# Largest values over partitions by TensorE and VectorE in place of GpSimd, with other places for loads, clearing and one split

## The edit

The `partition_all_reduce` calls go, eight for the weights and the context and one for the two biases. In their place TensorE multiplies a column of per-partition maxima, broadcast to 128 columns, with the identity, which puts the 128 values side by side on every partition, and VectorE reduces them; this is done in six groups. The loads of the value bias and the gates are issued behind x and the query weights. ScalarE copies all keys ahead of the split of the query weights, and takes the tanh of the gates later. The first LayerNorm is applied behind the query weights' scale. The low weights are cleared in halves at slots 0, 4, 6, 9 and 10, and the down weights are split in slots 12 and 13 in place of behind the slots.

```diff
+GROUPS = [(WK, WQ + 1), (WV, WV + 1), (WG, WG + 1), (WU, WU + 1), (WO, WO + 1), (WD, WD + 1)]
+READY = [5, 6, 7, 8, 9, 10]
+               12: [(WD, 0), (WD, 1)], 13: [(WD, 2), (WD, 3)]}
+CLEAR_STEPS = {0: [(0, 0), (0, 1)], 4: [(1, 0)], 6: [(1, 1)], 9: [(2, 0)], 10: [(2, 1)]}
...
 # sync: the order of the first loads
+            load_x(0)
+            sp.dma_start(pt_sb[:, :, :], wq.rearrange("(k p) n -> p k n", p=P)).then_inc(wq_loaded, 16)
             sp.dma_start(bv_sb[:, :], bv.partition_broadcast(P)).then_inc(small_loaded, 16)
...
-            load_x(0)
-            sp.dma_start(pt_sb[:, :, :], wq.rearrange("(k p) n -> p k n", p=P)).then_inc(wq_loaded, 16)
...
 # gpsimd
-                    pool.partition_all_reduce(gmax[:, n:n + 1], amax[:, n:n + 1], P,
-                                              bass.bass_isa.ReduceOp.max).then_inc(gmax_done, 1)
+            def clear(n, half):
+                lo = (wg_lo, wu_lo, wd_lo)[n]
+                count = lo.shape[1] // 2
+                pool.memset(lo[:, count * half:count * (half + 1), :], 0.0).then_inc(lo_cleared, 1)
...
-            pool.memset(wg_lo[:, :, :], 0.0).then_inc(lo_cleared, 1)
-            pool.memset(wu_lo[:, :, :], 0.0).then_inc(lo_cleared, 1)
             low_values(0)
             slots(0, False)
...
 # vector
+            def global_largest(g):
+                first, end = GROUPS[g]
+                dve.wait_ge(across_done, g + 1)
+                dve.tensor_reduce(gmax[:, first:end], across_bank(g)[:, 0:end - first, :], AX.X,
+                                  ALU.max).then_inc(gmax_done, 1)
+                dve.wait_ge(gmax_done, g + 1)
...
+            weight_scales(WQ)
             apply_layernorm1(0)
-            weight_scales(WQ)
             query_key_scales()
...
 # tensor
+            def across(g):
+                first, end = GROUPS[g]
+                pe.wait_ge(amax_done, READY[g])
+                if g > 0:
+                    pe.wait_ge(gmax_done, g)
+                if g == 2:
+                    pe.wait_ge(q_copied, 1)
+                for n in range(first, end):
+                    mm = pe.matmul(across_bank(g)[:, n - first, :], amax[:, n:n + 1].to_broadcast((P, P)), ident[:, :],
+                                   start=True, stop=True)
+                mm.then_inc(across_done, 1)
...
                 for c in range(KD):
                     query_chunk(b, c)
+                if isinstance(b, int) and b == 0:
+                    across(GROUP_OF[WV])
+                    pe.wait_ge(gmax_done, GROUP_OF[WV] + 1)
                 scores(b, 0, 0)
+                if isinstance(b, int) and b == 0:
+                    across(GROUP_OF[WG])
...
+                    if not swiglu:
+                        for n, quarter in LARGEST_STEPS.get(s, []):
+                            if n != WD or quarter == 3:
+                                across(GROUP_OF[n])
...
             for half in (0, 1):
                 for c in range(KD):
                     keys(c, half)
+            across(GROUP_OF[WQ])
             for half in (0, 1):
                 values(0, half)
             front(0)
...
 # scalar
-                if half == 0:
-                    split_weights(WQ, wq_hi[:, :, :], pt_sb[:, :, :])
+            split_weights(WQ, wq_hi[:, :, :], pt_sb[:, :, :])
```

More of the change, by code:

```diff
@@ L65 @@
 HALF = B // 2
-WQ, WV, WO, CX, WG, WU, WD, WK, VB, QB, KB = range(11)
+WK, CX, QB, KB, WQ, WV, WG, WU, WD, WO, VB = range(11)
 HI_ORDER = [WQ, WG, WU, WO, WD]
 SCALE_ORDER = [WQ, QB, KB, VB, WG, WU, WO, WD]
-AMAX_ORDER = [WK, CX, WQ, WV, WG, WU, WO, WD]
+GROUPS = [(WK, WQ + 1), (WV, WV + 1), (WG, WG + 1), (WU, WU + 1), (WO, WO + 1), (WD, WD + 1)]
+GROUP_OF = {WQ: 0, WV: 1, WG: 2, WU: 3, WO: 4, WD: 5}
+READY = [5, 6, 7, 8, 9, 10]
 V_STEPS = {0: 1, 1: 2, 2: 3, 4: 4, 5: 5, 7: 6, 8: 7}
@@ L77 @@
 SCALE_STEPS = {4: [WU], 5: [WO], 12: [WD]}
-SPLIT_STEPS = {1: [(WG, 2)], 2: [(WG, 3)], 4: [(WU, 0)], 5: [(WU, 1), (WU, 2)], 6: [(WU, 3)], 7: [(WO, 0)]}
+SPLIT_STEPS = {1: [(WG, 2)], 2: [(WG, 3)], 4: [(WU, 0)], 5: [(WU, 1), (WU, 2)], 6: [(WU, 3)], 7: [(WO, 0)],
+               12: [(WD, 0), (WD, 1)], 13: [(WD, 2), (WD, 3)]}
+CLEAR_STEPS = {0: [(0, 0), (0, 1)], 4: [(1, 0)], 6: [(1, 1)], 9: [(2, 0)], 10: [(2, 1)]}
 LOW_STEPS = {3: [WG], 7: [WU], 8: [WO]}
@@ L138, in attention_block @@
         half_neg = sb("half_neg", [P, TT], F32)
-        amax = sb("amax", [P, 8], F32)
-        gmax = sb("gmax", [P, 8], F32)
+        amax = sb("amax", [P, 11], F32)
+        gmax = sb("gmax", [P, 11], F32)
         amax_q = sb("amax_q", [P, 4], F32)
-        gmax_q = sb("gmax_q", [P, 4], F32)
         pow2 = sb("pow2", [P, 11], F32)
@@ L148, in attention_block @@
         q_scale = sb("q_scale", [P, 1], F32)
-        amax_b = sb("amax_b", [P, 2], F32)
-        gmax_b = sb("gmax_b", [P, 2], F32)
         qk_bound = sb("qk_bound", [P, 3], F32)
@@ L209, in attention_block @@
         small_loaded = sem("small_loaded")
+        bias_loaded = sem("bias_loaded")
         wq_loaded = sem("wq_loaded")
@@ L256, in attention_block @@
         k_stored = sem("k_stored")
-        b_amax_done = sem("b_amax_done")
-        b_gmax_done = sem("b_gmax_done")
+        amax_q_done = sem("amax_q_done")
+        across_done = sem("across_done")
         qk_scaling = sem("qk_scaling")
@@ L297, in attention_block, with across_bank @@
         block = ctx.enter_context(nc.Block())
+        def across_bank(g):
+            if g < 2:
+                return sc[:, :, :].rearrange("p t (n s) -> p (t n) s", s=P)
+            return big[2][:, :].rearrange("p (n s) -> p n s", s=P)
         def score_slot(b):
@@ L459, in _ @@
             for dst, src in ((bq_sb, bq), (bk_sb, bk)):
-                sp.dma_start(dst[:, :], src).then_inc(small_loaded, 16)
+                sp.dma_start(dst[:, :], src).then_inc(bias_loaded, 16)
+            load_x(0)
+            sp.dma_start(pt_sb[:, :, :], wq.rearrange("(k p) n -> p k n", p=P)).then_inc(wq_loaded, 16)
             sp.dma_start(bv_sb[:, :], bv.partition_broadcast(P)).then_inc(small_loaded, 16)
@@ L541, in residual @@
                 pool.tensor_tensor(stream(b)[:, t, :], stream(b)[:, t, :], bo_sb, ALU.add).then_inc(res_done, 1)
[L543 to L547, removed]
-                                              bass.bass_isa.ReduceOp.max).then_inc(gmax_done, 1)
-                else:
-                    pool.partition_all_reduce(gmax[:, n:n + 1], amax[:, n:n + 1], P,
-                                              bass.bass_isa.ReduceOp.max).then_inc(gmax_done, 1)
+            def clear(n, half):
+                lo = (wg_lo, wu_lo, wd_lo)[n]
+                count = lo.shape[1] // 2
+                pool.memset(lo[:, count * half:count * (half + 1), :], 0.0).then_inc(lo_cleared, 1)
             def slots(b, swiglu):
@@ L569, in slots @@
                             low_values(V_STEPS[s])
[L570 to L575, removed]
+                        for n, half in CLEAR_STEPS.get(s, []):
+                            if n == 0 and half == 0:
+                                pool.wait_ge(k_first, 1)
+                                pool.wait_ge(k_stored, 16)
+                            if n == 2 and half == 0:
+                                pool.wait_ge(v_done, B)
+                            clear(n, half)
                         if s == SLOTS // 2 + 2:
@@ L753, in slots @@
                         for n, quarter in SPLIT_STEPS.get(s, []):
+                            if n == WD and quarter == 0:
+                                act.wait_ge(v_done, B)
                             split_in_parts(n, quarter)
[L755 to L758, removed]
                 high_layernorm(1, b)
@@ L767, in front @@
                     copy_q(b, c)
-            act.wait_ge(small_loaded, 80)
-            act.activation(tgate[:, :], gates[:, :], ACT.Tanh).then_inc(tgate_done, 1)
+            act.wait_ge(bias_loaded, 32)
             for half in (0, 1):
@@ L781, in _ @@
             front(0)
+            act.wait_ge(small_loaded, 48)
+            act.activation(tgate[:, :], gates[:, :], ACT.Tanh).then_inc(tgate_done, 1)
             high_values(0)
@@ L812, in scales @@
                 dve.tensor_scalar(wscale[:, col], rpow2[:, col], W_TOP, None, ALU.mult).then_inc(scale_done, 1)
+            def global_largest(g):
[4 more added lines that the diff above has]
+                dve.wait_ge(gmax_done, g + 1)
             def weight_scales(n):
[L815 to L818, removed]
+                global_largest(GROUP_OF[n])
                 scales(n, gmax[:, n:n + 1])
             def value_scales():
+                dve.wait_ge(small_loaded, 48)
                 dve.tensor_reduce(v_bound[:, 0:1], bv_sb[:, :], AX.X, ALU.max,
                                   apply_absolute_value=True).then_inc(bound_done, 1)
-                dve.wait_ge(gmax_done, AMAX_ORDER.index(WV) + 1)
+                global_largest(GROUP_OF[WV])
```

(24 more changed lines are left out.)

## The computation

```python
# x (8, 512, 512), context (8, 77, 512), 16 heads of 32; all float32
x = x + tanh(g_xattn) * attention(layernorm(x), context, mask, Wq, bq, Wk, bk, Wv, bv, Wo, bo)
h = layernorm(x)
h = silu(h @ (w_gate / 127).T) * (h @ (w_up / 127).T)      # hidden size 1536, integer weights
x = x + tanh(g_ffn) * (h @ (w_down / 127).T)
```

## Where the time went without the edit

| what | value |
| --- | --- |
| time, median of 3 (lowest to highest) | 917.64 us (917.28 to 921.02) |
| the profiled execution's own time; its span | 918.17 us; 916.4 us |
| mean granted TensorE clock | 0.94 |
| busy: PE, DVE, ACT, POOL | 797.5, 585.0, 508.2, 328.4 us |
| the chain that ended last, by engine | PE 78%, DVE 6%, issue 6%, DMA 4%, POOL 2%, ACT 2% |
| start of the first `project` matmul on the chain | 184.17 us |

### Its profile

The page is one execution under the profiler, slowest core; times in us unless marked ns, Lnnn a source line. Parts: engine busy times, 40 slices in busy tenths (PEclk is TensorE's granted clock), DMA queues, the critical chain, the costliest instruction groups (busy, mean ns, idle before and its releaser), DMA issues.

```text
span 916.4 us, 13708 instructions
## 1 busy us (share of the span) xinstructions
PE 797.5 (87%) x3840; PEld 365.6 (40%) x3840; DVE 585.0 (64%) x1162; ACT 508.2 (55%) x1545; POOL 328.4 (36%) x367
## 2 busy tenths in 40 slices
PE   6486141098999999999999999999999999998998
PEld 4232010044444444444444444444444444443443
DVE  4662538365767676867686767676767776765341
ACT  1364365066962896289628962896279617961330
POOL 1034124322443244424442444244424442452230
PEclk9797675589999999999999999999999999999999
DMA  7391635242456345634563456345634563443001
GB/s 256 68 395 48 193 72 127 53 87 67 89 101 156 90 92 98 156 90 92 97 157 90 92 96 159 90 92 94 160 90 92 94 160 92 92 81 84 20 1 47
DMA packets 236439, 98.74 MB, mean 108 GB/s; under 512 B 213384, under 2 KB 219128, under 8 KB 236280
## 3 DMA queue, kind: packets, MB, share of 16 engines
q1 hardware_dynamic: 234536, 93.96, 44.2%
q10 hardware_dynamic: 1872, 4.41, 1.5%
HBM read 36.46 MB, written 11.54 MB: 52 GB/s over the span
## 4 chain that ended last, share of the span: by engine, by line
PE 78%; DVE 6%; issue 6%; DMA 4%; POOL 2%; ACT 2%; SPq 1%; DVEq 0%; POOLq 0%; ACTq 0%
PE big L1177 54%; PE big L1330 18%; PE sc L1177 5%; PE aux L1263 2%; DVE amax L799 2%; DMA xa<-in_x 1%; DMA stage_a<-in_wg_t 1%; ACT prob L651 1%; SPq L365 1%; DVE stats L889 1%; POOL wg_lo L600 1%; POOL wu_lo L601 1%; DVE amax_q L1009 1%; DVE xa L901 0%; DVE p L967 0%
## 5 line engine op out<-in xcount | busy, mean ns | idle before, releaser
L530 POOL TENSOR_TENSOR stage_a<-stage_b,stage_a 128x512 f16<-128x512 f32 x96 | 111.2, 1158 | 292.1 <-ACT stage_a L684 292.1
L1177 PE MATMUL big<-xt,wg_hi 128*128 128x512 f16 x768 | 182.9, 381 | 6.0 <-DMA xt<-xn 3.9
L1177 PE MATMUL big<-xt,wu_hi 128*128 128x512 f16 x768 | 181.7, 379 | 1.4 <-issue 1.4
L651 ACT ACTIVATE prob<-prob,nmax 128x77 f32<-128x77 f32 x512 | 176.1, 349 | 9.2 <-DVE nmax L958 9.2
L1330 PE MATMUL big<-wd_hi,stage_a 128*128 128x512 f16 x768 | 169.5, 379 | 0.0
L979 DVE SCALAR_TENSOR_TENSOR stage_b<-stage_b,big 128x512 f32<-128x512 f32 x96 | 65.7, 684 | 108.6 <-ACT stage_b L677 108.6
L1177 PEld LDWEIGHTS big<-xt,wu_hi 128*128 128x128 f16 x768 | 74.0, 98 | 95.1 <-issue 8.0
L1330 PEld LDWEIGHTS big<-wd_hi,stage_a 128*128 128x128 f16 x768 | 74.0, 98 | 93.2 <-issue 5.5
L1177 PEld LDWEIGHTS big<-xt,wg_hi 128*128 128x128 f16 x768 | 75.3, 98 | 88.5 <-issue 8.4
L661 ACT ACTIVATE p<-prob 128x616 f16<-128x616 f32 x128 | 91.1, 715 | 35.2 <-POOL prob L518 31.8
L518 POOL TENSOR_TENSOR prob<-prob,rsums 128x308 f32<-128x308 f32 x128 | 93.9, 753 | 23.2 <-issue 14.0
(11 more groups left out here) (124 smaller groups left out, 994.0 us busy)
## 6 DMA issues: line engine op xcount, KB each, us to landing
xa<-in_x SPq DMA_DIRECT2D x9, 1024.0 KB, 5.4
out<-x SPq DMA_DIRECT2D x28, 256.0 KB, 2.2
stage_a<-in_wg_t SPq DMA_DIRECT2D x1, 3072.0 KB, 11.6
stage_b<-in_wu_t SPq DMA_DIRECT2D x1, 3072.0 KB, 21.8
stage_a<-in_wd_t SPq DMA_DIRECT2D x1, 3072.0 KB, 11.3
x<-in_x SPq DMA_DIRECT2D x12, 256.0 KB, 2.8
x<-in_x ACTq DMA_DIRECT2D x12, 256.0 KB, 2.7
wd_lo<-in_ctx_t SPq DMA_DIRECT2D x2, 616.0 KB, 7.3
```

What stands on the lines that cost most here:

```text
L530: pool.tensor_tensor(h_lo[:, m, :], hf[:, m % 2, :], h_hi[:, m, :], ALU.subtract).then_inc(h_lo_done, 1)
L651: ins = act.activation(cols, cols, ACT.Exp, bias=nmax[:, c % 2, t, j:j + 1], accum_out=psums[:, c % 2, t, j:j + 1])
L1177: mm = pe.matmul(bank, lhs, rhs, start=(n == 0), stop=(n == len(pairs) - 1))
```

## On the chip

Faster: a run takes 2.7% less time than it did.

The changed kernel takes 892.48 us (median of four runs, 892.16 to 893.89) against 917.46 us for the kernel before: a ratio of 0.9725, 95% interval 0.9705 to 0.9744, 25.0 us less. The profiled execution took 892.2 us, its span 890.4 us.

A forecast was written before the change was run, and what follows sets the result against it. TensorE's matmuls bound the kernel from 184 us on; before that, GpSimd standstills on a chain hopping between DVE, ScalarE and GpSimd. 917.6 - 34 + 6 + 3 = 892.6, less a few microseconds of idle time: 889 us, between 875 and 903.

The forecast's parts named there:

- The gaps go, 34 us: GpSimd on the chain before 184 us: five standstills beside maxima over partitions, 34.0 us in sum, should all go.
- The value scales wait behind the query products and start the softmax about 6 us late: TensorE's value-scale product stands behind the last query product, ending at 55.3 us; first batch's softmax starts about 6 us later.
- Clearing in halves cancels, the early loads bring little: First slots: 5 us gate-weight clearing enters, up-weight clearing leaves, cancelling; early loads bring little, keys' products still precede the first maximum.
- The split ahead of the last probabilities costs 3 us: ScalarE: two quarters of the down weights' split come ahead of the last probabilities, costing about 3 us.
- Only 6 us for the value scales and 3 us for the split are given back: Losses counted against the 34 us: 6 us for the later softmax start, 3 us for the split on ScalarE.
- Behind 184 us the same matmuls, only sooner: From 184 us to the end: TensorE's matmuls form the chain, unchanged by the change, and only start sooner.
- the sum of 34 - 9 = 25 us: Whole kernel: 34 us of gaps gone less 6 and 3 us given back, taking 917.6 to 892.6 us.
- The further few microseconds: GpSimd idle time beside the five gaps: a few more microseconds should go, taking 892.6 to 889 us.
- The feared slower end: Gaps only hid equally long DVE and ScalarE work; new waits add 6 us, split 3 us: 926 us; slower 0.03.

## Review

### Why the prediction was nearly right, and which term it missed

The prediction was 889 us (875 to 903); 892.48 us came out. **The main cause is the one it named: GpSimd stood still for 5.8 to 7.2 us each time it went from ordinary arithmetic to a maximum over partitions and back, and without such an operation these standstills are gone.** Five of them on the chain summed to 34.0 us. Runs show the cause: with the maxima replaced and every move of loads, clearing and split undone the kernel took 890.7 us; with the moves of loads, key copies, tanh, clearing and split alone and the maxima left on GpSimd it took 910.47 us, against 916.94 us for the kernel before beside both. One maximum of constants that nobody reads, put back into the changed kernel, took 0.39 us of work and brought idle stretches of 5.79 and 7.01 us, and the time rose to 904.79 us, 10.7 to 12.3 us more. The Trainium skill, page GPSIMD Engine Reference, section Instruction dispatch, says that the first call of a freshly loaded routine pays a load of code of about 6 us that no instruction in the profile shows. The trace agrees in size, 5.79 us ahead of the maximum. That the standstills are such loads is not shown: the trace shows only that one comes at each of these changes, on the way back too.

Step by step:

- *The gaps go, 34 us.* Right. GpSimd's waits on "issue" between 60 and 184 us, 6.3 to 7.4 us each before, are all gone. The chain before held more of them than the five that were counted: 2.06 us from 21.11 us and 5.82 us from 24.77 us, and 3.05 us from 105.68 us. The first two gave little, since products of the keys on TensorE stand there now and the low query weights begin at 33.27 in place of 33.98 us.
- *The value scales wait behind the query products and start the softmax about 6 us late.* Right: the first exponential came at 73.52 in place of 66.81 us, and VectorE's largest gate weight, on the chain, began at 60.70 in place of 54.23 us. The query products in front of them began 1.1 us sooner than before but ended 1.4 us later (56.7 against 55.3 us), at a mean granted clock of 0.80 in place of 1.00. With the value maximum taken ahead of the query products the largest gate weight began at 54.37 us and the kernel took 885.32 us, 7 us less.
- *Clearing in halves cancels, the early loads bring little.* The runs agree: undoing loads, clearing and split together changed nothing that can be measured (ratio 0.9711 against 0.9725, intervals overlapping).
- *The split ahead of the last probabilities costs 3 us.* Not settled: with the split back behind the slots `project` began 1.25 us sooner, and the wait ahead of the first gate product was 1.97 in place of 1.45 us. The total was 890.62 us, 1.9 us less than 892.48 us by the medians and 3.2 us less through the ratios, with overlapping intervals.
- *Only 6 us for the value scales and 3 us for the split are given back.* This is the step that failed. TensorE has to take the new maxima in its order, and those of the up and output weights stood ahead of value products. TensorE waited 13.9 us for VectorE's largest up weight, then made the value product, and VectorE waited 3.56 us for that in turn. With those two maxima behind the value products the kernel took 886.13 us, about 6 us less. The sum held one such in-order wait, that of the value scales, and none for the up and output weights. The gate weights' maximum stands ahead of value products in the same way: TensorE waited 5.32 us ahead of it, and the next eight products held the chain for 5.84 us. No run moved that one.
- *Behind 184 us the same matmuls, only sooner.* Nearly: from the first `project` matmul to the end it is 732.2 us before (916.4 - 184.17) and 728.4 us after (890.4 - 162.01). Of these 3.8 us the first 96 matmuls give 1.5 us (23.79 to 22.30 us): the granted clock was 0.51, the lower level of 1.2 GHz, for the first 6 us of them before, and averaged 0.68 in the first 4.4 us after. Shorter waits at the first gate products give about 2 us (2.07 + 1.44 us before, 1.45 us after).

So the sum of 34 - 9 = 25 us came out at 25.0 us partly by chance: about 6 us of give-back was missing, and so were gains: 3.8 us behind the start of `project`, and 2.7 us where VectorE no longer works beside GpSimd (below). The further few microseconds that took the forecast from 892.6 to 889 us did not come net. The terms overlap on the chain and cannot be added exactly.

The feared slower end, gaps that only hid work as long as themselves, did not come: `project` began 22.2 us sooner.

### What to carry to other kernels

Where GpSimd shows idle time that waits for nothing, of nearly the same length beside every instruction of one kind, count the changes between that kind and the others, not its busy time: here nine operations of 0.4 us each were worth 25 us. A replacement on an in-order engine must stand where its input is ready and behind the work that others wait for: putting the value maximum ahead of the query products, and two others behind the value products, were each worth 6 to 7 us more, as measured one at a time.

### What the runs showed of the hardware that was not expected

It is the change of kind that brings the standstill, not the maximum. Two maxima that follow one another took 0.72 us together, from 14.10 us in the kernel before, with no idle time between them.

Clearing behind a maximum does not bring it. In the chain of the kernel before, a fill of a tile follows a maximum (L550) within 0.2 us, and the standstill comes only at the next arithmetic (L523):

```profile
60.88 0.38 POOL gmax L550
61.26 0.20 issue
61.46 5.29 POOL wg_lo L600
66.75 5.16 POOL wu_lo L601
71.91 0.07 POOLq L523 x2
71.97 6.78 issue
78.75 1.15 POOL xt L523
```

VectorE is slowed beside GpSimd's arithmetic. The four instructions that apply the first LayerNorm took 4.58 us in the timeline before, where GpSimd's L518 and L541 run over the same stretch, and 1.91 us after, where GpSimd had nearly ended:

```profile
170.83 1.54 POOL L518 TENSOR_TENSOR prob<-prob,rsums 128x308 f32<-128x308 f32 x2
170.88 4.58 DVE L901 TENSOR_SCALAR xa<-xa,mv,rstd 128x512 f32<-128x512 f32 x4 [7.74 <-POOL rstd L505]
...
172.33 4.25 POOL L541 TENSOR_TENSOR x<-x,stage_b 128x512 f32<-128x512 f32 x3
```

```profile
146.73 3.94 POOL L552 TENSOR_TENSOR x<-x,stage_b 128x512 f32<-128x512 f32 x3
...
150.44 1.91 DVE L898 TENSOR_SCALAR xa<-xa,mv,rstd 128x512 f32<-128x512 f32 x4
```

These 2.7 us lie on the chain before. With the spare maximum, which delayed both engines' work into the same stretch again, the four took 4.58 us again. The Trainium skill, page GPSIMD Engine Reference, section Specifications, says that GpSimd shares its SBUF interfaces with VectorE and that some VectorE instructions contend for them; the traces agree as far as they go, with 4.58 against 1.91 us.

TensorE's value products differ by the clock that it had after its waits. Behind the 13.9 us in which it waited for the largest up weight, eight of them held the chain for 4.63 us at a mean granted clock of 0.72 (97.1 to 102.4 us); eight others, without such a wait ahead of them, held it for 3.45 us at a granted clock of 1.00, the level of 2.4 GHz (74.5 to 78.1 us). So the wait of TensorE in its order was paid a second time in the products behind it, with about 1.2 us (4.63 - 3.45).
